# One core, attention, experts and ternary FFN: most of the first batch's expert rows are gathered and added inside the experts' stage

### What is the reference?

```python
x = x + xattn(layernorm(x), ctx_2048, ...)          # 8 batches of 256 tokens, 512 wide
x = x + moe(layernorm(x), gate_weight, w_gate, w_up, w_down)   # 64 experts, the 8 best of each token
x = x + memory_read(layernorm(x), ctx_2048, mask)   # scores, softmax, readout
x = x + ternary_ffn(layernorm(x), gate_w, up_w, down_w, gate_s, up_s, down_s)   # 1408 hidden
return x

# in moe:
y = jnp.sum(outs * topk_w[:, :, None], axis=1)      # eight weighted expert rows of each token
```

### What does the change do?

- After its last block gather in `experts`, GpSimd gathers batch 0's rows for places 0 to 6 of both tiles (14 gathers, into the buffers of the raw expert weights). Place k is gathered once all blocks up to those of expert 56 + k are stored; three gathers are in flight at most. VectorE adds them to `X` after its last block.
- In `finish`, GpSimd gathers only place 7 of batch 0 (two gathers) and goes on with batch 1. VectorE adds those two.
- In `finish`, SyncE issues its loads (memory tokens, mask, scales) after those two gathers have landed.
- The check whether the FFN's words are exact is split, its product on TensorE comes behind batch 0's scores, and only two of batch 1's adds, where it was six, stand ahead of batch 0's score maxima.
- At the start of `experts` the first gathers are issued ahead of the reads of `endb`. Some semaphores of the first stage are given back too.

```diff
-def experts(nc, h_dram, y_dram, W, Wgu, ffn_d, spares, ...):
+def experts(nc, h_dram, y_dram, W, Wgu, ffn_d, X, slot8, w8, spares, ...):
+        firsts, early = range(TPB), range(K - 1)
+        raw_rows = [W.raw_gu[:, :, :].rearrange("p c f -> p (c f)")[:, bass.ts(n, D)] for n in range(NWB * DC * 2 * I // D)] + [W.raw_d[:, n, :] for n in range(NWB * 2)]
+        AHEAD = 3
+        s_early, dveE = [sem(f"m_early{n}") for n in range(AHEAD)], Steps(nc, ctx, "m_dveE", [f"k{k}_{i}" for k in early for i in firsts])
...
-            groups = used_groups(eng, endb)
             name(0, 0)
             name(1, 1)
             for u in range(GB):
                 gather(0, u, 0)
+            groups = used_groups(eng, endb)
+            ends = [eng.value_load(endb[0:1, E - K + k:E - K + k + 1], min_val=E - K + k + 1, max_val=NBLK) for k in early]
...
+            eng.wait_ge(W.s_low_gu, E)
+            eng.wait_ge(W.s_low_d, E)
+            for k in early:
+                eng.wait_ge(s_y[0], (ends[k] + 1) // 2 * 16 + 16)
+                eng.wait_ge(s_y[1], ends[k] // 2 * 16 + 16)
+                apart(eng, s_apart)
+                for i in firsts:
+                    n = k * TPB + i
+                    if n >= AHEAD:
+                        eng.wait_ge(s_early[n % AHEAD], n // AHEAD * 16)
+                        apart(eng, s_apart)
+                    eng.indirect_dma_start(raw_rows[n], None, y_dram, bass.IndirectOffsetOnAxis(ap=slot8[:, i, k:k + 1], axis=0)).then_inc(s_early[n % AHEAD], 16)
...
             each_group(eng, begin, used, group)
+            dveB.wait(eng, 2 * FC - 1, "bits")
+            dveD.wait(eng, FC - 1, "words")
+            eng.tensor_tensor(low_bits[:, :], low_bits[:, :], held[:, WORDS, :].bitcast(I32), ALU.bitwise_or)
+            dveE.start(eng)
+            for k in early:
+                for i in firsts:
+                    n = k * TPB + i
+                    eng.wait_ge(s_early[n % AHEAD], (n // AHEAD + 1) * 16)
+                    if k > 0:
+                        dveE.wait(eng, 0, f"k{k - 1}_{i}")
+                    dveE.done(eng.scalar_tensor_tensor(X[:, i, :], raw_rows[n], w8[:, i, k:k + 1], X[:, i, :], ALU.mult, ALU.add), f"k{k}_{i}")
...
 # finish, SyncE
-            eng.dma_start(open8[:, :, :], a["mask"]...).then_inc(s_m, 16)
+            for i in TI:
+                eng.wait_ge(s_g[i][K - 1], 16)
...
             load(0)
+            eng.dma_start(open8[:, :, :], a["mask"]...).then_inc(s_m, 16)
...
 # finish, GpSimd
-            gather(0, places)
+            gather(0, places[-TPB:])
...
 # finish, TensorE
+            turn(0, "x3T", "n")
+            scores(0)
             eng.wait_ge(s_odd, 1)
-            eng.matmul(psc[0:1, 0, 0:1], odd[:, :], ones[:, :], start=True, stop=True).then_inc(s_sum, 1)
-            turn(0, "x3T", "n")
+            eng.matmul(py[0][0:1, 0:1], odd[:, :], ones[:, :], start=True, stop=True).then_inc(s_sum, 1)
+            turn_probs(0)
+            read(0)
             eng.wait_ge(s_exact, 1)
             apart(eng, s_apart)
             all_exact = eng.value_load(exact[0:1, 0:1], min_val=0, max_val=1)
-            scores(0)
-            turn_probs(0)
-            read(0)
             turn(0, "x4T", "n4_")
...
 # finish, VectorE
-                eng.wait_ge(s_g[i][k], (b + 1) * 16)
+                eng.wait_ge(s_g[i][k], (b + (k == K - 1)) * 16)
...
-            find_exact()
-            add(0, adds)
+            eng.sem_inc(dveA.sem, TPB * (K - 1))
+            dveA.at = TPB * (K - 1)
+            add(0, adds[-TPB:])
             moments_a(0)
             scales_a(0)
+            eng.wait_ge(s_m, 16)
+            link(eng.tensor_reduce(valid[:, :], open8[:, :, :], axis=AX.X, op=ALU.max))
             negatives(0)
-            add(1, adds[:6])
+            find_odd()
+            add(1, adds[:2])
             maxima(0)
-            add(1, adds[6:9])
+            find_exact()
+            add(1, adds[2:9])
             read_in(0)
```

More of the change, by code:

```diff
@@ L453, in _ @@
             v_bias(NT - 1)
-    return [s_qw, s_mean, s_centred] + [x.sem for x in (peK, peV, peQ, peKT, peQT, dveC, dveX, dveV, dveK, dveQ, dveS, actC, actX, actK, actQ, actKT, actQT, poolR)]
+    return [s_qw, s_mean, s_centred, s_high, s_low, s_mean_w, s_eps, s_id, s_o, s_rows] + [x.sem for x in (peK, peV, peQ, peKT, peQT, dveC, dveX, dveV, dveK, dveQ, dveS, actC, actX, actK, actQ, actKT, actQT, poolR)]
 def attend(nc, a, used_up, qT, kT, V, Wraw, Wo, ident, y_dram, ffn_gu, ffn_d):
@@ L1107, in norm_scales, with experts @@
     link(eng.scalar_tensor_tensor(lnp[:, :, 1], mv[:, :, 0], -1.0, lnp[:, :, 0], ALU.mult, ALU.mult))
-def experts(nc, h_dram, y_dram, W, Wgu, ffn_d, spares, low_bits, s_ffn, blk_tok, endb, blk_tab, ident):
+def experts(nc, h_dram, y_dram, W, Wgu, ffn_d, X, slot8, w8, spares, low_bits, s_ffn, blk_tok, endb, blk_tab, ident):
     with ExitStack() as ctx:
@@ L1505, in _ @@
         def _(eng):
-            eng.dma_start(open8[:, :, :], a["mask"].unsqueeze(0).to_broadcast([P, B, S])).then_inc(s_m, 16)
+            for i in TI:
+                eng.wait_ge(s_g[i][K - 1], 16)
             for s in s_o:
@@ L1514, in _ @@
             load(0)
+            eng.dma_start(open8[:, :, :], a["mask"].unsqueeze(0).to_broadcast([P, B, S])).then_inc(s_m, 16)
             eng.dma_start(gs[:, :], a["gate_s"]).then_inc(s_s, 16)
@@ L1703, in _ @@
             link(eng.memset(ones[:, :], 1.0))
-            eng.wait_ge(s_m, 16)
-            link(eng.tensor_reduce(valid[:, :], open8[:, :, :], axis=AX.X, op=ALU.max))
             def add_expert(b, i, k):
@@ L1789, in store, with find_odd @@
                 dveY.done(eng.tensor_tensor(o[:, i, :], o[:, i, :], X[:, b * TPB + i, :], ALU.add), f"o{i}")
-            gathered = spares[:, :, :].rearrange("p i (n d) -> p (i n) d", d=D)[:, WORDS, :].bitcast(I32)
-            def find_exact():
-                link(eng.tensor_tensor(low_bits[:, :], low_bits[:, :], gathered, ALU.bitwise_or))
+            def find_odd():
                 link(eng.tensor_scalar(low_bits[:, :], low_bits[:, :], LOW_BITS, None, ALU.bitwise_and))
@@ L1798, in find_exact @@
                 eng.sem_inc(s_odd, 1)
+            def find_exact():
                 eng.wait_ge(s_sum, 1)
-                link(eng.tensor_scalar(exact[:, :], psc[0:1, 0, 0:1], 0.0, None, ALU.is_equal))
+                link(eng.tensor_scalar(exact[:, :], py[0][0:1, 0:1], 0.0, None, ALU.is_equal))
                 eng.sem_inc(s_exact, 1)
@@ L1960, in build @@
             place(nc, a, W, Wgu, ffn_gu, s_ffn, L, mask16, cum16, m8, slot8, w8, blk_tok, endb, blk_tab, tab_dram)
-            experts(nc, h_dram, y_dram, W, Wgu, ffn_d, spares, low_bits, s_ffn, blk_tok, endb, blk_tab, ident)
+            experts(nc, h_dram, y_dram, W, Wgu, ffn_d, X, slot8, w8, spares, low_bits, s_ffn, blk_tok, endb, blk_tab, ident)
         Wdn = sb("ffn_d", [P, FC, D], F32R)
```

### What did one profiled run look like?

The page is one execution under the profiler, slowest core; times in us unless marked ns, Lnnn a source line. Parts: engine busy times, 40 slices in busy tenths (PEclk is TensorE's granted clock), DMA queues, the critical chain, the costliest instruction groups (busy, mean ns, idle before and its releaser), DMA issues. The chain is left out here.

```text
span 1572.8 us, 37508 instructions
## 1 busy us (share of the span) xinstructions
PE 1414.7 (90%) x8673; PEld 1196.2 (76%) x8674; DVE 1027.5 (65%) x2067; ACT 905.3 (58%) x2048; POOL 615.0 (39%) x704
## 2 busy tenths in 40 slices
PE   7999899999843999999999999999981689999998
PEld 5887566667622888989898889888871578888888
DVE  5555488876687576777777666666635556766642
ACT  5555588873375576767676666766641334444442
POOL 1222387761142222222223233323217476666422
PEclk9999699999955999999999999999995799999999
DMA  6221791001171487878777877777638464444200
GB/s 220 81 88 54 262 362 53 2 5 54 54 314 31 158 275 275 286 265 293 259 256 271 288 251 251 263 237 261 228 113 281 140 180 136 134 137 135 80 14 28
DMA packets 93284, 278.19 MB, mean 177 GB/s; under 512 B 12757, under 2 KB 12886, under 8 KB 92502
## 3 DMA queue, kind: packets, MB, share of 16 engines
q1 hardware_dynamic: 69526, 199.67, 36.2%
q0 software_dynamic: 23680, 77.61, 16.0%
HBM read 209.07 MB, written 76.81 MB: 182 GB/s over the span
## 5 line engine op out<-in xcount | busy, mean ns | idle before, releaser
L1205 POOL DMA_INDIRECT xg<-h_rows,idx x168 | 180.8, 1076 | 463.9 <-PE m_x L1243 454.3
L1258 PE MATMUL m_g<-wgu_high,bxTh 128*128 x660 | 235.4, 357 | 3.5 <-DVE bxTl L1329 3.1
L1258 PE MATMUL m_g<-wgu_low,bxTh 128*128 x660 | 223.1, 338 | 0.0
L1258 PE MATMUL m_g<-wgu_high,bxTl 128*128 x660 | 223.0, 338 | 0.0
L1658 PE MATMUL f_g<-x4T_high,ffn_gu 128*128 128x256 f32 x704 | 176.6, 293 | 10.4 <-DVE f_hid L1836 5.9
L1658 PE MATMUL f_g<-x4T_low,ffn_gu 128*128 128x256 f32 x704 | 169.6, 282 | 0.0
L1329 DVE TENSOR_TENSOR bxTl<-m_x,bxTh 128x512 fp32r<-128x512 f32 x166 | 114.8, 692 | 81.0 <-ACT bxTh L1396 65.4
L1063 DVE TENSOR_TENSOR wgu_low<-raw_gu,wgu_high x61 | 107.3, 1759 | 82.6 <-ACT wgu_high L1053 79.3
L1414 ACT ACTIVATE y<-m_y 128x512 f32<-128x512 f32 x164 | 98.3, 600 | 104.4 <-PE m_y L1278 88.1
L1548 POOL DMA_INDIRECT G<-y_rows,slot x128 | 131.9, 1031 | 51.8 <-issue 47.5
L1278 PE MATMUL m_y<-wd_high,hidTm 128*128 x328 | 143.8, 439 | 5.2 <-DVE hidTm L1343 3.6
(11 more groups left out here) (264 smaller groups left out, 3312.7 us busy)
## 6 DMA issues: line engine op xcount, KB each, us to landing
raw_gu<-in_exp_gu SPq DMA_DIRECT2D x64, 768.0 KB, 6.6
y_rows<-y SPq DMA_DIRECT2D x164, 256.0 KB
raw_d<-in_exp_d SPq DMA_DIRECT2D x64, 512.0 KB, 7.4
y_rows<-zero SPq DMA_DIRECT2D x64, 256.0 KB, 3.4
ffn_gu<-ffn_gu_words SPq DMA_DIRECT2D x1, 5632.0 KB, 22.2
raw_c<-in_ctxT SPq DMA_DIRECT2D x16, 256.0 KB, 2.6
X<-in_x SPq DMA_DIRECT2D x4, 1024.0 KB, 5.7
h_rows<-h SPq DMA_DIRECT2D x16, 256.0 KB, 2.0
```

The lines of the kernel that those rows point to most:

```text
L1205: eng.indirect_dma_start(xg[:, u, :].bitcast(F32), None, h_dram, bass.IndirectOffsetOnAxis(ap=idx[half][:, u:u + 1], axis=0)).then_inc(s_g ...
L1258: m = eng.matmul(pg[u % 2][:, 0:2 * I], xT[l][:, u % 2, c, :], W.gu[r][:, buf * DC + c, :], start=c == 0 and n == 0, stop=c == DC - 1 and ...
```

### How long did it take before?

| | |
|---|---|
| median of 3 runs | 1570.71 us (1570.06 to 1575.04) |
| profiled execution | 1574.58 us, its span 1572.8 us |
| PE busy | 1414.7 us, 90% of the span |
| DVE, ACT, POOL busy | 1027.5, 905.3, 615.0 us |
| `finish` begins | about 1180 us after the span's start |

### What did the forecast say?

At the seam of experts and finish, GpSimd's gathers and the data they bring were taken to bound the kernel. The sum was 1570.7 less 8.5, 1562.2 us, from an earlier norm and read's add; range 1555 to 1569.

### Did it help?

Run time stayed within half a per cent, down by 0.34%.

| | before | after |
|---|---|---|
| median of the timed runs (16 each) | 1571.01 us | 1566.43 us |
| lowest to highest | 1568.63 to 1577.10 | 1562.78 to 1570.23 |
| ratio, 95% interval | | 0.9966 (0.9956 to 0.9976) |
| profiled execution, its span | 1574.58, 1572.8 us | 1564.40, 1562.6 us |

The account below looks back on a forecast made before the run.

Parts of the forecast that it names:

- the end of the read's add: In finish, the read was expected to be added at about 1221 us where it was 1230.3 us.
- fourteen gathers in the experts' stage bring the first norm 7 to 8 us sooner: Seam of experts and finish: 14 gathers move into idle time, about 20 us; norm at 1201 or 1202, before 1209.1.
- the loads that follow the gathers cost some 2 us at the scores: In finish, loads now issued after the gathers reach batch 0's scores some 2 us late.
- the maxima no longer wait behind six adds: In finish, batch 0's maxima escape six batch 1 adds, one of which waited 5.13 us; no gain of its own given.
- 3.5 MB less is moved beside the load of the down words: In finish, less traffic shares the down words' load, counted as a help; 3.5 MB, no time given.
- the 16 gathers of batch 2 and all behind them come 8 to 9 us sooner, and the steady batches stay: After the seam, batch 2's 16 gathers and all following come some 8 to 9 us earlier; steady batches unchanged.
- The strongest way to the other side: Gathers beside last blocks' stores take 10.9 us, experts' stage ends 25 to 30 us later, about 1585 us; slower 0.07.

### Why the time fell into the predicted range, and the gain did not come from where it was put

The forecast was 1562.2 us, 8.5 us below the kernel before, in a range of 1555 to 1569 us. Measured were 1566.4 us, 4.6 us below (ratio 0.9966, 0.9956 to 0.9976). Sign and range held, the range thanks to its width: it reached from 16 us to 2 us below the kernel before. The sum did not hold. The norm's gain, put at 7 to 8 us, was 4.1 us; at the end of the read's add, put at 9 us, it was 4.4 us; and the order of VectorE's adds, to which I gave no figure of its own, carries the gain.

**The main cause of the measured gain is the order of VectorE's adds.** The change put two instead of six adds of batch 1 ahead of batch 0's score maxima. The whole change with that line put back gave a ratio of 1.0002 (0.9987 to 1.0018), and the FFN's first gate product came 4.6 us later than in the change as it is (times inside a trace are counted here from the start of the experts' last block gather). That line alone, in the kernel before, gave 0.9972 (0.9958 to 0.9986). Before, VectorE stood in the adds, one of them 5.13 us behind a late gather, while the scores lay finished for 3.2 us; the same adds fit without a wait behind the maxima, under TensorE's transposes and read.

How much of the gain the order gives without the early gathers is known less well. In its one trace the maxima came 2.3 us sooner, the gate product 4.2 us, as in the whole change, and the end of the span 2.8 us, where the whole change has 4.8 us. The gate product flatters it, because TensorE's granted clock in the read was 1.00 there and 0.67 before. What the early gathers add to the order, three in flight, the timed runs do not resolve (0.9966 against 0.9972).

**Step: fourteen gathers in the experts' stage bring the first norm 7 to 8 us sooner.** Measured: 4.1 us. The stage's end was mis-sized. I had the last early gather 20 us behind the experts' last block gather, the mark; it went at 25.7 us. The first went 2.9 us behind the mark where I had 1 us, and three in flight gave one each 1.75 us, not 1.4 us; the first nine, beside the stores of the last blocks, took 4.3 us to land in the middle and 5.5 us at most, where I had 3.8 us. So `finish` began 14.7 us later than before, not 9. The rest went better than predicted: from the first gather of `finish` to the norm 9.3 us, where I had about 11.5 us. 28.1 us before, less 9.3, less 14.7 is the 4.1 us. With all 14 gathers in flight they went one each 1.29 us, the norm came another 6.3 us sooner, and the kernel took 1558.4 us, ratio 0.9921 (0.9899 to 0.9943): of all that was varied in the changed kernel, the limit of three cost the most. The Trainium skill, "DMA: Bandwidth & Descriptors", section "Anatomy of one DMA — SWDGE (gpsimd) path", fits a DMA of GpSimd as 2.0 us and its bytes at 436 GB/s, which would be 2.6 us for these 256 KB (an estimate from that page). By that estimate three in flight would keep up with GpSimd, which issues one each 1.3 us. These gathers took 3.5 us at the least, so the measurement decides: a depth of three leaves GpSimd idle here.

**Step: the loads that follow the gathers cost some 2 us at the scores.** The step had the wrong load. The memory tokens were there in time: the norm came 4.1 us sooner and the scores ended 4.4 us sooner. It was the mask that came late. It is issued behind the memory tokens and among batch 1's gathers, in a stretch where the DMA engines are 96% busy, and took 8.4 us to land, where it took 4.3 us at the head of the stage. VectorE waited 5.08 us for it, with 4.3 us of its own work (the reduction of the mask, its row, the check of the words) behind it and ahead of the adds and maxima. The change had put that work there, and the prediction had no term for it.

**Step: the maxima no longer wait behind six adds.** The prediction gave this no figure; 7 to 8 us at the norm, less 2 us for the loads, and 9 us at the read's add leave 3 to 4 us for it. They still began 3.4 us behind the scores' end (3.2 us before): the wait had changed its name from a gather to the mask. With the mask alone issued at the head of the stage they began 0.1 us behind it, the first gate product came another 2.8 us sooner, and the kernel took 1566.8 us where the kernel before took 1573.1 us on the same chip, ratio 0.9954 (0.9941 to 0.9967). The interval overlaps the changed kernel's; it is the trace that tells the two apart. So this wait took back much of what the early gathers had brought.

**Step: 3.5 MB less is moved beside the load of the down words.** Nothing came of it. The memory tokens and the mask were now issued into that stretch, so batch 1's gathers from 1193 to 1216 us took 10.1 us in the middle to land, where those from 1202 to 1226 us took 5.4 us before, and the down words took 16.5 us, where they took 10.5 us. With all loads of the stage issued at its head again, batch 1's gathers took 5.6 us in the middle and the down words 9.6 us.

**Step: the 16 gathers of batch 2 and all behind them come 8 to 9 us sooner, and the steady batches stay.** The gathers came 4.2 us sooner, the end 4.8 us against the same mark. The steady batches did stay: from the first gate product to the end 335.1 us before and 334.5 us after.

**The strongest way to the other side,** gathers of 10.9 us in the experts' stage, did not come: they landed in 3.5 to 5.5 us. Its price was too low besides: fourteen gathers 3.6 us apart are 50 us against the forecast's 20 us, so the stage would have ended some 40 us later than before, not 25 to 30 us. The long landings came one stage later, 9.5 us in the middle and 13.3 us at most, where 16 gathers, the memory tokens, the mask and the 2.8 MB of down words meet. The Trainium skill, "DMA: Bandwidth & Descriptors", section "Issuing engines are not separate DMA queues", says that the DMAs of all issuing engines run on the same 16 DMA engines and interleave; the traces agree. With SyncE's load of the down words put later (in the changed kernel with six adds ahead of the maxima) these adds had no wait left for GpSimd's gathers, where two of them had waited 2.3 us, though the mask still took 8.5 us.

With the mask first, the norm is 5.1 us sooner than with the order of the adds alone, and the maxima 4.8 us, but the gate product only 2.9 us. The 1.9 us between are lost at the read's add: VectorE waited 1.76 us for a gather of batch 1 that took 13.4 us to land, was in its adds until 1 us after TensorE had ended the read, and added the read only then. The fix for it, fewer adds ahead of the read's or the down words later, was not tried in that kernel, nor was the mask first together with fourteen gathers in flight.

### What carries over to other kernels?

When work is moved across a stage's seam, look at what the engine that should profit does next, in its own order: here VectorE exchanged a wait of 5.1 us for a gather for one of 5.1 us for a mask. Put small loads that a first step needs (a mask) ahead of large traffic, and work that waits for late data behind the step that the critical engine waits for. Choose the number of gathers in flight by the landing under load over the issue pace (here 4.3 us over 1.3 us, so more than three; only three and fourteen were tried), and read a change at a seam from a mark inside the trace, since clock changes elsewhere moved whole spans by as much as the change. Check the clock behind the mark too: here a gain of 4.2 us at one mark was 2.8 us at the end.

### What did the runs show of the hardware?

- A profile can name the wrong releaser of a wait: 5.8 us of waits put down to the experts' stores fell to 0.3 us when only the limit of three gathers in flight was lifted to fourteen.
- TensorE's granted clock made up half of the difference between the two profiled spans, 4.85 of 10.2 us, in a stretch of the attention where DMA was 97% to 103% busy and the code the same. After the seam it varies as well. The eight matmuls of the read took 5.3 us at a mean granted clock of 0.70 in the changed kernel, and with the mask first they took 3.7 us at 1.00, the full 2.4 GHz:

```profile
1214.40:1219.70 5.30, 5.27 (x8) 2.08 (x8) 3.91 (x9) 0.00 (x0) 0.70 (x1) 0.70 0.98 370
```

```profile
1217.95:1221.65 3.70, 3.69 (x8) 1.44 (x8) 1.94 (x4) 0.00 (x0) 2.19 (x3) 1.00 1.02 385
```

  TensorE had paused 2.2 us ahead of the turned probabilities there, 3.3 us in the changed kernel. But with all loads first it had paused 2.2 us too, and the read took 5.4 us at 0.68. In all eight traces the read took 3.7 to 6.5 us, at a granted clock of 1.00 down to 0.56, so the marks behind the scores carry up to 2 us and more of the clock's chance.
